# Attention: two stretches of weighted-sum matmuls of each half batch joined behind the transposition of the maxima

## What was changed

On TensorE alone, the order of the program changes. In the first half of a batch, `weighted(b - 1, 1, 0)` moves from ahead of `turn_max(b, 0)` to behind it, directly ahead of `weighted(b - 1, 1, 1)`. In the second half, `weighted(b, 0, 1)` moves from behind `products(b, 4)` to ahead of `pair(b + 1, 0)`, directly behind `weighted(b, 0, 0)`; in the last batch that half keeps its order.

```diff
-                if not first:
-                    weighted(b - 1, 1, 0)
                 turn_max(b, 0)
                 if first:
                     pe.wait_ge(p_added, 2)
                     products(b, 0)
                 if not first:
+                    weighted(b - 1, 1, 0)
                     weighted(b - 1, 1, 1)
                 pair(b, 8)
                 products(b, 1)
...
                 turn_max(b, 1)
                 if one_more:
                     weighted(b, 0, 0)
+                    weighted(b, 0, 1)
                     pair(b + 1, 0)
                 if b == 2:
                     query(1, 1)
                 products(b, 4)
-                weighted(b, 0, 1)
                 if one_more:
                     pair(b + 1, 2)
                 else:
+                    weighted(b, 0, 1)
                     pe.wait_ge(norm_ready, 5)
```

## The program it belongs to

```python
qh = _head_split(q @ Wq.T + bq)      # 16 heads of 16
kh = _head_split(k @ Wk.T + bk)
vh = _head_split(v @ Wv.T + bv)
scores = jnp.einsum('bhqd,bhkd->bhqk', qh, kh) / np.sqrt(D_K)
scores = jnp.where(mask == 0, -jnp.inf, scores)
probs = jax.nn.softmax(scores, axis=-1)
out = jnp.einsum('bhqk,bhkd->bhqd', probs, vh)
```

## Where the time went without the edit

| what | value |
|---|---|
| median of three runs | 729.56 us |
| the profiled execution | 732.47 us, its span 730.5 us |
| TensorE matmul busy | 697.7 us (96%) |
| VectorE busy | 451.9 us (62%) |
| ScalarE busy | 310.0 us (42%) |
| GpSimd busy | 374.3 us (51%) |
| weighted-sum matmuls (L1741) | 3% of the chain that ended last |
| score pairs (L1699) | 2% of that chain |

### Profiler output for the unedited kernel

One profiled execution on the slowest core, in us unless ns is written; L12 is line 12 of the kernel. 1 busy time (PEld: TensorE's weight loads), 2 busy tenths in 40 slices (PEclk: granted clock), 3 DMA queues, 4 the chain that ended last, 5 costly groups with the idle time before them and its releaser, 6 DMA issues.

```text
span 730.5 us, 12180 instructions
## 1 busy us (share of the span) xinstructions
PE 697.7 (96%) x4092; PEld 609.0 (83%) x4092; DVE 451.9 (62%) x885; ACT 310.0 (42%) x505; POOL 374.3 (51%) x412
## 2 busy tenths in 40 slices
PE   4999998999999899979999999999999999999996
PEld 2679876878887689869999999999999999999995
DVE  5674456555656756547657666666756656756755
ACT  1445334644444634333444345344434533534430
POOL 5634325545554535635745844834845745655521
PEclk9999999999999899999999999999999999999999
DMA  8255027646562003600220220220220220211001
GB/s 307 69 191 139 2 90 178 173 120 202 160 163 67 1 1 132 245 0 19 69 87 1 85 86 0 86 86 0 86 86 0 86 67 19 86 36 51 1 0 51
DMA packets 41717, 60.81 MB, mean 83 GB/s; under 512 B 9832, under 2 KB 31208, under 8 KB 41296
## 3 DMA queue, kind: packets, MB, share of 16 engines
q1 hardware_dynamic: 41680, 60.33, 27.2%
HBM read 51.37 MB, written 8.94 MB: 83 GB/s over the span
## 4 chain that ended last, share of the span: by engine, by line
PE 73%; DVE 3%; DMA 2%; POOL 2%; ACT 1%; issue 1%; SPq 0%; DVEq 0%
PE bank L1573 23%; PE bank L1942 19%; PE bank L1917 17%; PE bank L1741 3%; PE bank L1699 2%; PE bank L1715 2%; DMA raw<-down 2%; PE bank L1655 2%; PE bank L1725 2%; DVE x L1058 1%; ACT prob L813 1%; PE bank L1882 1%; PE bank L1617 0%; PE bank L1750 0%; PE bank L1853 0%
## 5 line engine op out<-in xcount | busy, mean ns | idle before, releaser
L674 POOL TENSOR_TENSOR wlo<-raw,whi 128x512 fp32r<-128x512 f32 x28 | 37.9, 1353 | 149.0 <-ACT whi L963 149.0
L985 ACT ACTIVATE hhi<-hidw 128x896 fp32r<-128x896 f32 x56 | 53.2, 949 | 117.9 <-PE bank L1942 117.9
L1573 PE MATMUL bank<-qhl,whi 128*128 128x448 f32 x352 | 102.0, 371 | 1.3 <-ACT sg L934 1.2
L1446 DVE TENSOR_TENSOR hidw<-bank,sg 128x448 f32<-128x448 f32 x112 | 69.6, 622 | 41.1 <-PE bank L1573 41.1
L1437 DVE TENSOR_TENSOR sg<-bank,kept 128x448 f32<-128x448 f32 x112 | 69.2, 618 | 39.6 <-PE bank L1917 39.4
L1454 DVE TENSOR_TENSOR hlo<-hidw,hhi 128x896 fp32r<-128x896 f32 x56 | 66.0, 1178 | 43.2 <-ACT hhi L985 43.2
L1216 DVE CUSTOM_DVE_ANT_0 scored<-bank,mbias 112x375 f32<-112x375 f32 x128 | 65.1, 546 | 32.6 <-PE bank L1699 30.7
L1942 PE MATMUL bank<-hhi,wlo 128*128 128x448 f32 x228 | 83.7, 367 | 0.0
L1942 PE MATMUL bank<-hlo,whi 128*128 128x448 f32 x228 | 83.4, 366 | 0.0
L1942 PE MATMUL bank<-hhi,whi 128*128 128x448 f32 x228 | 83.3, 366 | 0.0
L1573 PEld LDWEIGHTS bank<-qhl,whi 128*128 128x128 f32 x352 | 66.2, 190 | 8.2 <-issue 2.3
(11 more groups left out here) (228 smaller groups left out, 1623.4 us busy)
## 6 DMA issues: line engine op xcount, KB each, us to landing
keys<-k_dram SPq DMA_DIRECT2D x48, 188.0 KB, 3.4
raw<-gate SPq DMA_DIRECT2D x16, 512.0 KB, 4.6
raw<-up SPq DMA_DIRECT2D x16, 512.0 KB, 5.5
raw<-down SPq DMA_DIRECT2D x16, 512.0 KB, 6.2
k_dram<-khl SPq DMA_DIRECT2D x16, 376.0 KB, 3.3
cwb<-cw_dram SPq DMA_DIRECT2D x1, 3584.0 KB, 11.2
qm<-q_dram SPq DMA_DIRECT2D x48, 56.0 KB, 2.8
wsq<-square SPq DMA_DIRECT2D x4, 512.0 KB, 10.3
```

Of the source, the lines that this page charges most:

```text
L674: pool.tensor_tensor(down_pair(wlo, n), down_raw(n), down_pair(whi, n).bitcast(F32), ALU.subtract).then_inc(d_lo, 1)
L985: act.activation(hhi[:, c, :].rearrange("p (h t) -> p h t", h=2), hidw[:, 2 * c:2 * c + 2, :], ACT.Copy)\
L1446: dve.tensor_tensor(hidw[:, k, :], bank[:, 2 + k % 2, 0:HALF], sgs[n % 2][:, (C11, C12, C21, C22)[k], :], ALU.mult).then_inc(block_out, 1)
L1573: last = mm(o, w, m, start=i == 0, stop=i == n - 1)
```

## Timing with the edit

About level: a run takes 0.26% more time than it did.

| | before | after |
|---|---|---|
| median, timed together, 20 runs each | 728.94 us (728.07 to 730.62) | 731.31 us (728.95 to 732.26) |
| ratio | | 1.0026, 95% interval 1.0018 to 1.0033 |
| the profiled execution, its span | 732.47 us, 730.5 us | 728.95 us, 727.0 us |
| TensorE busy in the span | 697.7 us | 691.0 us |

The medians lie 2.4 us apart; the ratio, which is used from here on, makes the changed kernel slower by about 1.9 us (1.3 to 2.4 by its interval). The two profiled executions show the opposite order. They can't be compared by their spans: TensorE's granted clock fell to 1.2 GHz at about 164, 250 and 314 us in the first, and at 312 us alone in the second. The kernel before was therefore traced twice more, and from here on the comparisons are of stretches in which both traces have the same clock.

The account below looks back on a forecast made before the run. TensorE was taken to have no slack in the attention's steady batches, 16.7 of 17.0 us busy. Gains of 6 x 0.14 against losses of 6 x 0.2 us gave +0.4 on 729.56, so 729.9 us, between 728.0 and 731.4.

Parts of the forecast that it names:

- the likeliest case: Whole kernel: time stays within 0.3%, chance 0.70; faster had 0.14 and slower 0.16.
- two terms of opposite sign: Steady batches: 6 x 0.14 us gained in the first halves against 6 x 0.2 us lost in the second.
- The second half of a batch: Second pair waits for score banks from VectorE; biases, exponential and products come about 0.2 us late in some six batches.
- The saving that the forecast gave TensorE alone: Second half: the joined group covers the smaxT wait of 0.22 us and one seam goes, 0.45 us gained.
- The first half: Turn of the maxima behind both weighted groups costs 0.10 us for 0.24, gaining about 0.14 us in each of six batches.
- The last batch: Its turn waits for VectorE's maximum, costing about 0.25 us, which the earlier weigh-in on GpSimd gives back.
- The forecast's own alarm: Whole kernel: slower by over 0.3% would need 0.4 us more in each batch.

Follow-up runs that it names:

- the first repeat: The kernel before, unchanged, timed and traced again: 728.87 us, ratio 0.9994; a later unchanged run of it took 728.95 us, ratio 1.0006.

## Looking back

### Why the prediction was right, and where it was not

The forecast was 729.9 us against 729.56, in a range from 728.0 to 731.4, and no change over 0.3% as the likeliest case. The changed kernel took 731.31 us, 1.0026 times the kernel before (1.0018 to 1.0033). The range and the verdict held, the size did not: +0.4 us was forecast, and the loss is about 1.9 us. The result lies 0.1 us inside the range, and in part by luck: two terms of opposite sign were both too small, and the place where the loss arises was forecast to cost nothing.

**The main cause.** The joined weighted-sum groups gain and lose the same amount in the steady batches. The loss arises at the end of the attention: from the last batch but one's second turn to the second transposition of the normalized x, 23.54 us passed for 22.22 before, in traces with the same clock. The six batches ahead of it took 111.36 us for 111.30, everything behind it 477.62 for 477.59. With the first half of the last batch alone put back to the order of before, the stretch took 22.72 us, and the kernel 1.0002 to 1.0004 times the time of before in two sessions.

**The second half of a batch: right mechanism, too small a term.** The forecast counted that the second pair of scores would wait for VectorE to give its banks back, and that the biases would start 3.48 us behind the turn for 3.25 before. The trace shows 3.48 us in batches 3, 4 and 5, a hit to which two misses add up: the first pair started 1.37 us behind the turn and not 1.50, and its second maximum was out 1.65 us later and not 1.52. In batches 0, 1 and 6 the biases came 0.5 to 0.6 us later and not 0.2, since the pair there had not waited for the copied maxima before and the join saved no wait; in batch 2 they came 0.05 us later. With this join alone the way from batch 0's second turn to batch 6's, six joins, grew by 1.81 us where 6 x 0.2 = 1.2 was forecast. The saving that the forecast gave TensorE alone, 0.45 us, is 0.41 by its own rows (0.22 and 0.19), which the outcome does not hang on.

**The first half: right mechanism, too small a term.** A cheaper turn of 0.10 us for 0.24 was forecast and found. That 48 weighted-sum matmuls in a row take 1.27 us, where two groups of 24 took 0.70 each, was not counted. With this join alone the same way fell by 1.81 us; forecast were 6 x 0.14 = 0.84. Together the steady batches come out even (+0.06 us), where the forecast had them lose 0.4 us.

**The last batch: the step that failed.** The forecast said that its first turn would have to wait for VectorE's maximum, at a cost of 0.25 us, and that GpSimd's earlier weigh-in (the operation that spreads the maxima) would give this back. The wait came: TensorE stood idle 0.52 us ahead of the turn, for 0.23 ahead of the group that had stood there. The weigh-in came 0.4 us earlier, but behind batch 6's turn the normalizations began only 0.07 us earlier with this join alone, and then took 0.84 us longer, 3.26 us for 2.42. The shift had moved GpSimd's work against VectorE's: the 0.24 us in which GpSimd had stood idle between two of its stages shrank to 0.10, and the third normalization took 1.12 us for 0.40, the first 0.55 for 0.41. VectorE's variance of four numbers, beside the earlier weigh-in, took 0.83 us for 0.35, but a later wait for TensorE shrank by as much, so it was not paid. With GpSimd's three weight subtractions moved behind its next inverse root, the same four normalizations took 1.38 us, 0.40 each. So it is the GpSimd work beside them that lengthens them. How, the ends show: each of the four ended 0.15 us behind the end of a GpSimd operation. The Trainium skill, "SBUF — State Buffer", section "SBUF: two separate sides", calls the pair of ports that VectorE and GpSimd share an exclusive lock, held for a whole instruction, with the loser blocked. The trace agrees with it: 0.40 us with GpSimd idle, 0.55 to 1.12 us beside its operations of 0.72 to 0.98 us, and always the same 0.15 us from the end of one. The forecast also took no more than 0.2 us from batch 6, whose later biases alone bring 0.5 us.

**The forecast's own alarm.** It said that a loss of over 0.3% would need 0.4 us more in each batch. From its sum of +0.4 us to 2.2 us it takes 1.8 us, 0.3 in each of six batches; and the 1.3 us that came did not come batch by batch.

**What stays open.** The traces with one clock account for 1.5 us, 1.3 of it at the end of the attention; the first timing gave 1.9 us (1.3 to 2.4), a second one a ratio of 1.0040 (1.0025 to 1.0056), 2.9 us. The clock does not explain the rest: executions with the same mean granted clock lie 2.5 us apart, at 0.994 and at 0.996. In the timings behind the first one 19 of 105 executions of the kernel before took less than 728 us, and none of the changed kernel's 26 took less than 728.95. Why was not shown.

### What to carry to other kernels

A reordering on the busiest engine that comes out even there can still move the small work of other engines against each other. Look at the last stage, where another engine's chain sets the end, and ask which two engines will now run side by side. Where VectorE's normalizations (a subtraction and a scaling in one operation) run beside GpSimd's elementwise work, price them to the end of the GpSimd operation that is under way, and look whether that GpSimd work can go behind the next thing that the chain needs. And a product group that fills the time between two users of a double buffer is worth more there than joined to its twin: count the return of the buffer before taking the filler away.

### What the runs showed of the hardware

- One VectorE operation of 112 x 256, with the same tiles, took 0.40 us with GpSimd idle and up to 1.12 us beside it; in the stage looked at here, those that took longer than 0.42 us ended 0.15 us behind the end of a GpSimd operation. A VectorE operation on 112 x 4 numbers took 0.83 us when it began 0.13 us behind the start of a GpSimd operation of 0.93 us, and 0.35 us when it began 0.6 us behind it; both times it ended 0.03 us behind that operation's end.
- 48 matmuls of 17 weight columns and 112 moving columns in a row took 1.27 us on the chain, two runs of 24 with another operation between them 1.40 us.
- TensorE's granted clock fell to 1.2 GHz at different places in executions of one and the same kernel. Two stretches of the kernel before, in the first repeat and in the second; TensorE had stood idle for 0.9 us until 162.5 and 162.8 us, and for 2.9 us until 310.8 and 312.2 us:

```profile
164.00:168.00 4.00, 4.00 (x65) 3.20 (x64) 1.61 (x7) 1.38 (x3) 1.79 (x3) 1.00 0.99 292
312.00:316.00 4.00, 4.00 (x22) 3.67 (x21) 1.85 (x3) 0.22 (x1) 1.58 (x4) 1.00 0.00 0
```

```profile
164.00:168.00 4.00, 4.00 (x55) 3.27 (x58) 1.10 (x3) 0.84 (x2) 0.00 (x0) 0.66 1.00 270
312.00:316.00 4.00, 3.81 (x13) 3.47 (x14) 0.62 (x1) 0.69 (x2) 3.00 (x7) 0.69 0.00 0
```

The clock column reads 1.00 in the first pair, 0.66 and 0.69 in the second. The spans were 725.3 and 728.0 us, more apart than what this change moves.
